# Routing of a mixture of experts: choice in three groups, prefixes as scans, lists in parts of four columns

## The edit

The experts are chosen in three groups of 8, 4 and 4 tiles; the first two groups are handled in the router block, the first of them inside its loop. The mask is stored by expert and then by tile, as fp32r, and the triangle and the ones of the counting products are fp32r constants made in the router block. The prefixes over tiles and over experts are one scan each. The list has 8 parts of four token tiles; its operands are fp32 and carry two values instead of three (the share is no longer split in two). The shares are computed behind the operands of the first part. The owner of each list tile is counted with the tiles on partitions and turned to a row by a small product behind the list products.

```diff
-CHOSEN_EARLY = 10
+GROUPS = (0, 8, 12, NTILE)
...
+                pool.memset(keep["carry"][:], 1.0).then_inc(const_made, 1)
+                pool.wait_ge(const_made, 2)
+                pool.memset(keep["carry"][:].rearrange("p (e t) -> p e t", e=NE)[:, :, 0:1], 0.0)
+                pool.affine_select(out=below[:], in_=one[:], compare_op=ALU.is_gt, fill=0.0, base=0,
+                                   pattern=[[1, P]], channel_multiplier=-1).then_inc(const_made, 1)
+                pool.tensor_tensor(keep["ranker"][:], below[:], one[:], ALU.subtract)
+                pool.tensor_tensor(keep["adder"][:], one[:], one[:], ALU.mult)
...
-                    if n + 1 == NTILE:
+                    if n == NTILE - 5:
                         dve.wait_ge(prefer_made, 1)
-                        dve.wait_ge(b_done, CHOSEN_EARLY // PAIR)
-                        choose(dve, keep, 0, CHOSEN_EARLY)
+                        dve.wait_ge(b_done, GROUPS[1] // PAIR)
+                        choose(dve, keep, 0, 0)
+                    if n == NTILE - 3:
+                        choose(dve, keep, 0, 1)
+                dve.wait_ge(b_done, GROUPS[2] // PAIR)
+                choose(dve, keep, 1, 0)
+                choose(dve, keep, 1, 1)
...
-        PART = NTILE // 8
-        HELD = 4
+        PART = NTILE // 4
+        HELD = 3
-        VALUES = 3
-        lane_hot = [sb(f"lane_hot{i}", [P, PART, SLOTS], F32R) for i in range(HELD)]
+        VALUES = 2
+        lane_hot = [sb(f"lane_hot{i}", [P, PART, SLOTS]) for i in range(HELD)]
...
+                pool.tensor_scalar(token[:], token[:], float(NT), None, ALU.subtract).then_inc(consts, 1)
...
-                    for v, part in ((1, share_hi[:].bitcast(F32)), (2, share_lo[:])):
-                        pool.tensor_tensor(listed[i % HELD][:, :, v, :], tile_hot[i % HELD][:], over_lanes(part[:, c, tiles], COLS),
-                                           ALU.mult).then_inc(share_done, 1)
+                    pool.tensor_tensor(listed[i % HELD][:, :, 1, :], tile_hot[i % HELD][:], over_lanes(share[:, c, tiles], COLS),
+                                       ALU.mult).then_inc(shared, 1)
...
-                pe.matmul(ps_r[:].rearrange("p t e -> p (t e)"), before[:], flat, start=True, stop=True)
-                pe.matmul(ps_c[:].rearrange("p t e -> p (t e)"), ones[:], flat, start=True, stop=True).then_inc(ranks_ready, 1)
+                pe.matmul(ps_c[:], keep["adder"][:], mask[:], start=True, stop=True).then_inc(ranks_ready, 1)
+                pe.matmul(ps_r[:], keep["ranker"][:], mask[:], start=True, stop=True).then_inc(ranks_ready, 1)
...
+                pe.wait_ge(owner_done, 1)
+                pe.matmul(ps_w[:], owner[:NST, 0:1], keep["ident"][:NST, :NST], start=True, stop=True).then_inc(owner_turned, 1)
...
-                choose(dve, keep, CHOSEN_EARLY, NTILE)
-                dve.wait_ge(consts, 9)
+                choose(dve, keep, 2, 0)
+                choose(dve, keep, 2, 1)
...
-                then(dve.memset(prefix[:, 0, :], 0.0))
-                then(dve.tensor_copy(prefix[:, 1:, :], ps_c[:, :NTILE - 1, :]))
-                here, there, d = prefix, keep["key"], 1
-                while d < NTILE:
-                    then(dve.tensor_copy(there[:, :d, :], here[:, :d, :]))
-                    then(dve.tensor_tensor(there[:, d:, :], here[:, d:, :], here[:, :NTILE - d, :], ALU.add))
-                    here, there, d = there, here, 2 * d
+                then(dve.tensor_tensor_scan(upto[:], keep["carry"][:], ps_c[:], 0.0, ALU.mult, ALU.add))
...
-                while d < NE:
-                    then(dve.tensor_copy(there[:, :d], here[:, :d]))
-                    then(dve.tensor_tensor(there[:, d:], here[:, d:], here[:, :NE - d], ALU.add))
-                    here, there, d = there, here, 2 * d
+                then(dve.tensor_tensor_scan(ends[:], by_tile(keep["carry"][:])[:, 1, :], count[:], 0.0, ALU.mult, ALU.add))
...
+                    if i == 0:
+                        dve.wait_ge(ratio_done, 1)
+                        then(dve.tensor_scalar(more[:], ratio[:], 1.0, None, ALU.add))
+                        then(dve.reciprocal(share[:, 0, :], more[:]))
+                        then(dve.tensor_tensor(share[:, 1, :], ratio[:], share[:, 0, :], ALU.mult))
+                        dve.sem_inc(share_done, 1)
...
-                then(dve.tensor_tensor(passed[:], tile_no[:, :NST].unsqueeze(2).broadcast_to([P, NST, NE]),
-                                       ends[:].unsqueeze(1).broadcast_to([P, NST, NE]), ALU.is_ge))
+                then(dve.tensor_scalar(passed[:], ends[:], tile_col[:, 0:1], None, ALU.is_le))
                 then(dve.tensor_reduce(owner[:], passed[:], AX.X, ALU.add))
                 then(dve.tensor_scalar(owner[:], owner[:], float(NE - 1), None, ALU.min))
...
-                then(dve.tensor_copy(keep["weight"][:], ps_l[:, 1, :NST]))
-                then(dve.tensor_tensor(keep["weight"][:], keep["weight"][:], ps_l[:, 2, :NST], ALU.add))
+                then(dve.tensor_copy(keep["weight"][:], ps_l[:, 1, :NST]))
+                dve.wait_ge(owner_turned, 1)
+                then(dve.tensor_copy(keep["owner"][0:1, :], ps_w[:]))
+                then(dve.tensor_copy(owner_row[:], ps_w[:]))
+                then(dve.tensor_tensor(keep["apart"][0:1, 1:], owner_row[:, 1:], owner_row[:, :NST - 1], ALU.is_equal))
```

More of the change, by code:

```diff
@@ L1035, in router_stage @@
         gate_in, gate_done, fold_done = sem("gate_in"), sem("gate_done"), sem("fold_done")
-        prefer_made = sem("prefer_made")
+        prefer_made, const_made = sem("prefer_made"), sem("const_made")
+        one, below = sb("one", [P, P]), sb("below", [P, P])
         t_ready, hi_done, lo_done, l_ready, l_done = (sem(n) for n in ("t_ready", "hi_done", "lo_done", "l_ready", "l_done"))
@@ L1116, in _ @@
                           allow_small_or_imprecise_dtypes=True).then_inc(prefer_made, 1)
+                pool.memset(one[:], 1.0).then_inc(const_made, 1)
+                pool.memset(keep["carry"][:], 1.0).then_inc(const_made, 1)
[3 more added lines that the diff above has]
+                                   pattern=[[1, P]], channel_multiplier=-1).then_inc(const_made, 1)
+                pool.wait_ge(const_made, 3)
+                pool.tensor_tensor(keep["ranker"][:], below[:], one[:], ALU.subtract)
+                pool.tensor_tensor(keep["adder"][:], one[:], one[:], ALU.mult)
             @block.scalar
@@ L1160, in _, with choose @@
                                           ALU.subtract).then_inc(gate_done, 1)
-                    if n + 1 == NTILE:
+                    if n == NTILE - 5:
                         dve.wait_ge(prefer_made, 1)
-                        dve.wait_ge(b_done, CHOSEN_EARLY // PAIR)
-                        choose(dve, keep, 0, CHOSEN_EARLY)
-def choose(dve, keep, first, last):
-    n = [0 if first == 0 else CHOOSE_STEPS]
+                        dve.wait_ge(b_done, GROUPS[1] // PAIR)
[5 more added lines that the diff above has]
+                choose(dve, keep, 1, 1)
+def choose(dve, keep, group, c):
+    first, last = GROUPS[group], GROUPS[group + 1]
+    n = [group * CHOOSE_STEPS + c * 6]
     tiles = slice(first, last)
@@ L1180, in choose @@
     prefer = keep["prefer"][:].unsqueeze(1).broadcast_to(shape)
[L1181 to L1196, removed]
+    best, pick = keep["best"][c], keep["pick"]
+    chosen = keep["chosen"][:, c, tiles, :]
+    then(dve.tensor_reduce(best[:, tiles], logits, AX.X, ALU.max))
+    then(dve.tensor_tensor(key, logits, over_e(best), ALU.is_equal))
+    then(dve.tensor_tensor(key, key, prefer, ALU.mult))
+    then(dve.tensor_reduce(pick[:, tiles], key, AX.X, ALU.max))
+    then(dve.tensor_tensor(chosen, key, over_e(pick), ALU.is_equal))
+    if c == 0:
+        then(dve.scalar_tensor_tensor(logits, chosen, -3e38, logits, ALU.mult, ALU.add))
+    else:
+        then(dve.tensor_tensor(keep["mask"][:].rearrange("p (e t) -> p t e", e=NE)[:, tiles, :],
+                               keep["chosen"][:, 0, tiles, :], chosen, ALU.add))
+CHOOSE_STEPS = 12
 def route_stage(nc, io, keep):
@@ L1209, in route_stage @@
         mask, chosen = keep["mask"], keep["chosen"]
-        pos, prefix = (sb(n, every) for n in ("pos", "prefix"))
+        pos, upto = sb("pos", every), sb("upto", [P, NE * NTILE])
+        by_tile = lambda ap: ap.rearrange("p (e t) -> p t e", e=NE)
         at = sb("at", [P, TOPK, NTILE, NE])
@@ L1220, in route_stage @@
         token = sb("token", [P, NTILE])
-        before, ones = sb("before", [P, P]), sb("ones", [P, P])
         tiles_i = sb("tiles_i", [P, NE], I32)
-        count, base, end = sb("count", [P, NE]), sb("base", [P, NE]), sb("end", [P, NE])
+        count, begins, ends = sb("count", [P, NE]), sb("begins", [P, NE]), sb("ends", [P, NE])
+        entries_made = sem("entries_made")
         COLS = NST + NST % 2
         tile_no = sb("tile_no", [P, COLS])
-        passed = sb("passed", [P, NST, NE])
```

(98 more changed lines are left out.)

## What the kernel has to compute

```python
x = x + xattn(layernorm(x), ctx, ctx, itok, Wq, Wk, Wv, Wo)      # x: (8, 256, 1024)

def ffn(hid, gate_w, u, g, d):                    # called as x + ffn(layernorm(x), ...)
    x = hid.reshape(-1, H)                        # 2048 x 1024
    probs = softmax(x @ gate_w.T)                 # 16 experts
    vals, idx = top_k(probs, 2)
    vals = vals / sum(vals)
    w = zeros((bs, 16)).at[rows, idx].set(vals)
    gate_out = (x @ g.T).reshape(bs, 16, 112)
    up_out = (x @ u.T).reshape(bs, 16, 112)
    h = silu(gate_out) * up_out
    return einsum('bei,hei,be->bh', h, d.reshape(H, 16, 112), w)
```

## The kernel as it stood

| what | value |
|---|---|
| time, median of 3 runs | 1197.69 us (1196.24 to 1198.36) |
| the profiled execution's own time | 1198.34 us |
| its span in the profile | 1196.6 us |
| PE (TensorE) busy | 1067.8 us, 89% |
| DVE (VectorE) busy | 708.2 us, 59% |
| ACT (ScalarE) busy | 530.3 us, 44% |
| POOL (GpSimd) busy | 566.0 us, 47% |
| end of the chain of work that ended last | PE e_g 12%, e_y 7%, e_x 4% of the span |

### Profiler output for the unedited kernel

The page is one execution under the profiler, slowest core; times in us unless marked ns, Lnnn a source line. Parts: engine busy times, 40 slices in busy tenths (PEclk is TensorE's granted clock), DMA queues, the critical chain, the costliest instruction groups (busy, mean ns, idle before and its releaser), DMA issues. The chain is left out here.

```text
span 1196.6 us, 21687 instructions
## 1 busy us (share of the span) xinstructions
PE 1067.8 (89%) x7513; PEld 891.6 (75%) x7513; DVE 708.2 (59%) x1397; ACT 530.3 (44%) x1481; POOL 566.0 (47%) x774
## 2 busy tenths in 40 slices
PE   5978699999956899999999999986946999999995
PEld 5967578888845788888888888865825888887883
DVE  5976687584347688888888888855581222222221
ACT  4310311211146677777777777731531333333331
POOL 5521333544367666666665656630042444444442
PEclk9989799999978899999999999998957999999998
DMA  7431534624883937474847565048994888888885
GB/s 263 176 106 71 193 88 124 176 88 108 205 199 86 228 94 180 121 183 125 188 119 183 145 143 137 38 155 305 427 257 124 176 188 175 200 179 181 182 191 94
DMA packets 91470, 197.45 MB, mean 165 GB/s; under 512 B 8368, under 2 KB 50352, under 8 KB 89776
## 3 DMA queue, kind: packets, MB, share of 16 engines
q1 hardware_dynamic: 77840, 146.89, 42.9%
q0 software_dynamic: 13536, 49.29, 19.3%
HBM read 132.71 MB, written 63.44 MB: 164 GB/s over the span
## 5 line engine op out<-in xcount | busy, mean ns | idle before, releaser
L900 POOL TENSOR_SCALAR a_prob<-a_prob,a_inverse 128x256 f32<-128x256 f32 x512 | 241.3, 492 | 164.8 <-DVE a_inverse L912 164.8
L858 ACT ACTIVATE a_prob<-a_s,a_neg_max 128x256 f32<-128x256 f32 x512 | 236.1, 474 | 73.3 <-DVE a_neg_max L984 72.5
L806 PE MATMUL a_t<-ident,a_prob 128*128 128x128 f32 x1024 | 139.9, 281 | 24.5 <-POOL a_prob L900 23.7
L984 DVE TENSOR_REDUCE a_neg_max<-a_s 128x4 f32<-128x1024 f32 x128 | 152.9, 1195 | 6.8 <-PE a_s L795 6.8
L1514 PE MATMUL e_g<-gu,e_x_t 128*128 x752 | 152.4, 356 | 2.2 <-ACT e_x_t L1559 2.2
L1514 PEld LDWEIGHTS e_g<-gu,e_x_t 128*128 128x128 f32 x752 | 140.6, 193 | 16.5 <-issue 16.1
L806 PEld LDWEIGHTS a_t<-ident,a_prob 128*128 128x128 f32 x1024 | 117.4, 144 | 32.0 <-POOL a_prob L900 30.6
L1484 POOL DMA_INDIRECT out<-e_y,kept_token x47 | 74.5, 1586 | 104.8 <-DMA out<-e_y,kept_token 78.0
L836 PE MATMUL a_o<-a_w_hi,a_c_hi 128*128 128x512 f32 x256 | 112.1, 438 | 4.8 <-DVE a_x L932 4.1
L529 PE MATMUL q_q<-rounded,q_w_hi 128*128 128x512 f32 (+1 forms) x256 | 102.8, 402 | 2.9 <-DVE q_x_lo L565 2.9
L858 ACT ACTIVATION_READ_ACCUMULATOR a_prob<-a_s,a_neg_max 128x1 f32 x512 | 104.3, 204 | 0.0
(11 more groups left out here) (202 smaller groups left out, 1956.4 us busy)
## 6 DMA issues: line engine op xcount, KB each, us to landing
rounded<-q_scr SPq DMA_DIRECT2D x128, 256.0 KB, 5.4
gu<-gu SPq DMA_DIRECT2D x8, 1792.0 KB, 17.2
kv_raw<-ctx_t SPq DMA_DIRECT2D x16, 512.0 KB, 7.2
space<-x SPq DMA_DIRECT2D x16, 512.0 KB, 5.7
q_scr<-q_q_hi SPq DMA_DIRECT2D x32, 256.0 KB, 2.7
q_scr<-q_q_lo SPq DMA_DIRECT2D x32, 256.0 KB, 3.3
rounded<-k_scr SPq DMA_DIRECT2D x32, 256.0 KB, 8.4
a_x<-x SPq DMA_DIRECT2D x8, 1024.0 KB, 7.0
```

What stands on the lines that cost most here:

```text
L806: mm = pe.transpose(ps_t[:, c, r * P:(r + 1) * P], prob[:, n % RING, r, c * P:(c + 1) * P], ident[:])
L858: e = act.activation(prob[:, n % RING, r, :], ps_s[n % 2][:, r, :], ACT.Exp, bias=neg_max[:, n % RING, r:r + 1], accum_out=total[:, n % RI ...
L900: e = pool.tensor_scalar(prob[:, n % RING, r, :], prob[:, n % RING, r, :], inverse[:, n % RING, r:r + 1], 1.0, ALU.mult, ALU.mult)
L984: dve.tensor_reduce(neg_max[:, n % RING, :], ps_s[n % 2][:], AX.X, ALU.max, negate=True).then_inc(max_done, 1)
```

## Expected

VectorE was taken to bound the chain from the router's last product to the first gather. Row indices 9 us earlier, less 2.5 us for the shared gather, gave about 6.5 us less: 1191.3 us, range 1187.5 to 1195.3.

## Measured

About level: a run takes 0.21% less time than it did.

| what | before | after |
|---|---|---|
| time, median of 14 runs each | 1197.62 us (1196.13 to 1199.45) | 1195.05 us (1193.72 to 1197.62) |
| the profiled execution's own time | 1198.34 us | 1195.59 us |
| its span | 1196.6 us | 1193.9 us |
| first gather issued | 902.54 us | 893.11 us |
| first gather landed | 907.16 us | 903.87 us |

The ratio after to before is 0.9979, 95% interval 0.9971 to 0.9987: 2.6 us less, where 6.4 us less had been forecast.

What follows compares the result with a forecast made beforehand.

Steps and rivals of the forecast that it cites:

- VectorE alone sets the pace: Between the router's last product and first gather, VectorE issues nearly without pause, so shorter steps there shorten the chain.
- the list operands begin near 877 instead of 884.4: Ahead of the list loop: fewer tiles chosen last, about 1 us; one-pass count products, about 1; two scans, about 4.5 less.
- the list loop takes 11 to 14 us instead of 14.7: List loop: VectorE could finish in 9 us, but TensorE ends it with 64 fp32 records.
- the 0.25 us that bounded the sum: List loop on TensorE: each of 64 fp32 product records takes at most 0.25 us at the half clock.
- turning the owner of each list tile to a row: Behind the last list product: the turn adds 0.5 us, while the smaller owner count saves time before that product.
- the row indices are ready near 892 instead of 901: End of routing, ahead of the first gather: indices come 9 us earlier, part of which is given back.
- the first gather shares the DMA engines with the load of the down weights: First gather, 4.6 us on free engines: the down load fills them until about 900, costing 2.5 us more.
- a way to a slower kernel, 1200 us: Gathers queue behind the down load, TensorE's clock stays half longer, list products take 0.4 us a record; slower had chance 0.02.
- the expert stage is unchanged: The expert stage behind the first gather keeps its time, neither adding to nor reducing the gain.

## Afterwards

### Why the direction was right and the size was not

The change made the kernel 2.6 us faster (ratio 0.9979, 0.9971 to 0.9987). The forecast was 1191.3 us, 6.4 us less. The main cause of the small gain: the routing became 9.43 us shorter, but the first gather of token rows, which used to start on free DMA engines, is now issued while the load of the down weights is still running, and took 10.75 us instead of 4.61 us. 6.14 us of the 9.43 us were given back in that one wait. It has two parts. The gather's queue moved nothing for 5.41 us after the issue, until the load ran out, where it had taken 1.89 us: 3.5 us. From there to the landing it was 5.35 us instead of 2.73 us: 2.6 us more, with the second gather already queued, so that 1.03 MB of the two had moved at the landing instead of 0.69 MB. How much of the 2.6 us the second gather causes, and how much the last packets of the load, which went on until 902 us, no run separates.

Step by step:

- Forecast: VectorE alone sets the pace, and the list operands begin near 877 instead of 884.4. Right. The last choice ended earlier, so the first count product started at 871.14 instead of 872.37; it fed the prefixes at 871.75 instead of 874.57; the prefix part up to the positions ran 1.8 us (871.75 to 873.53) instead of 6.1 us (874.57 to 880.70). List operands began at 877.26.
- Forecast: the list loop takes 11 to 14 us instead of 14.7, with TensorE as its end. Right by the bounds, 12.6 us from the first operand to the reading of the list (877.26 to 889.88), with 0.8 us of share arithmetic inside. The 14.7 us of before ran to the last product; to the reading of the list it was 15.4 us. That TensorE ends the loop held for its middle: VectorE waited 0.45, 0.75 and 0.35 us for its products, the first two while the granted clock was 0.50. Then the clock rose to full, and the last parts went at the pace of their operands. The 64 records took 10.02 us, 0.16 us each, well under the 0.25 us that bounded the sum.
- Forecast: turning the owner of each list tile to a row adds 0.5 us behind the last product. About 0.4 us. From the first read of the list to the issue of the gather it is 3.23 us instead of 2.81.
- Forecast: the row indices are ready near 892 instead of 901, 9 us earlier. The gather was issued at 893.11 instead of 902.54, 9.43 us earlier.
- Forecast: the first gather shares the DMA engines with the load of the down weights and takes 2.5 us more for it. This is the step that failed. That the load would lengthen the gather was right, but the term was mis-sized: it measured 6.14 us. For the first 5.4 us behind the issue there was no sharing either: the load's queue moved and the gather's did not. The prediction had also named a way to a slower kernel, 1200 us. Its first condition, gathers that queue behind the load, is what the packets show, while list products of 0.4 us a record did not come (0.20 us at the half clock, 20 records in 4 us), and the first expert tile took 5.49 us instead of 5.51 us. Queueing alone thus cost 6.14 us and left part of the gain. The term accounts for the missing gain: the forecast of about 6.5 us less the 3.6 us of this term, and plus the 0.4 us by which the route stage beat its estimate, is 3.3 us, as the gather landed 3.29 us earlier (903.87 against 907.16).
- Forecast: the expert stage is unchanged. Right for TensorE, whose last product ended 3.3 us earlier too. Of the 3.3 us, 0.6 us are missing at the end of the span: from the issue of the last scattered add to the end it was 11.2 us before and 11.8 us after. In the four experiments it was 11.5 to 12.1 us, one trace each; why it varies is open.

That the overlap is the cause is shown by runs. With the last of the four pieces of the down load issued only after the gather had landed, the gather of the changed kernel took 4.76 us, and the ratio to the kernel before fell to 0.9924 (0.9898 to 0.9950), 5.9 us by the traces. The same hold in the kernel before, whose gather is issued with the load over, changed nothing (0.9998, 0.9984 to 1.0012). With the scans turned back to doubling steps the gather was issued 4.28 us later, shrank to 7.90 us and landed only 1.4 us later; with that edit and the hold together, 3.8 of 4.0 us showed in the landing. These last two are readings of one trace each; the costs by the ratios of the median times, 2.0 us and 2.8 us, are not told apart by their intervals.

A bound that was at hand would have sized the term. The traces fit a gather that lands when all traffic in flight is through, the load and both gathers. In the trace before, the down load kept the engines full until about 901 us at 270 GB/s. Two gathers of 0.52 MB each (128 rows of 4 KB) add 1.05 MB, an estimate of 3.9 us at that rate, so the last byte is due near 905 us however early the gather is issued. It landed at 903.87, with a load that ran out somewhat earlier than before (from 899 us its queue moved 0.03 MB in a microsecond). The Trainium skill, "DMA: Bandwidth & Descriptors", section "Queues, rings and completion order", says that each DMA engine round-robins between the queues it has work for and drains a whole packet from one before it switches. The trace does not show such turns between the two queues: in the 5.4 us behind the gather's issue the load's queue moved 1.54 MB (102 packets) and the gather's queue none. For this case the measurement decides; why the gather's queue had no turn until the load ran out is open.

### What to carry to other kernels

Before a faster stage is credited with its whole gain, look at the first transfer behind it and at the DMA share at its new time of issue: if the engines are full there, price that transfer as landing with the end of all that is queued, its own successors on the same queue included, and not at the length it had on idle engines. This is what one kernel showed, with one load and one kind of gather. Then ask which part of the queued load is not needed yet; here 1.8 MB issued after the gather gave back 5.9 us, more than twice what the change had brought. A saving made ahead of such a floor can look small (1.4 us seen of 4.3 in one trace) and be worth nearly its full length once the floor is gone (3.8 of 4.0).

### What the runs showed of the hardware that was not expected

The fp32 list products, two records each, were not the burden that their number suggests. In the changed kernel the 64 records kept TensorE busy for the whole of 880 to 884 us at a granted clock of 0.50 (the 1.2 GHz level), 20 records in 4 us, and then the clock was 0.97 of full (the 2.4 GHz level) from 884 to 888 us, with 34 records. Before the change, with fp32r operands and gaps between its products (3.36 us busy of 4), it stayed at 0.50 through the whole loop, 884 to 900 us. The raised clock did not last to the expert stage: with TensorE idle behind the list it was back at 0.50 from 896 us, so the first expert tile was no faster (5.49 us instead of 5.51 us).

VectorE's comparison of 512 elements took 0.69 us while GpSimd was idle and 0.99 us where it began while GpSimd was multiplying (879.23 us, the products from 878.94 us); of 192 elements it took 0.36 and 0.66 us. One that began just before a product kept its time: 0.68 us at 882.12, with a product from 882.29 us. The Trainium skill, "GPSIMD Engine Reference", section "1. Specifications", names contention between the two over SBUF for VectorE instructions with two SBUF inputs, and these rows agree. Halving the product work of GpSimd thus probably gave VectorE time too; no run tested it alone.

A scan along 256 elements with an operand in PSUM took 0.69 us, against 0.42 us for an addition of 256 elements in the trace before: longer than one such addition, and shorter than two. Not every step gained: the addition that makes the positions went from 0.42 to 0.58 us on counts that are stored by expert and then by tile; no run shows why.
